# A twelve-block transformer kernel: the order in which the steps of two job streams are issued

## The edit

`ORDER` is another string. It was joined of 14 stretches from three measured orders (the old one and two that were searched), and changes from one to another at places where both have issued the same steps. Nothing else in the kernel differs. Compared step by step (a digit belongs to the step behind it), both strings have 8,123 steps; steps 1340 to 1531, 1809 to 3031, 3737 to 4173, 4775 to 5458, 6007 to 7160 and 7781 to 8123 are the same in both, and the rest, about 4,090 steps, stands in six changed stretches. The digits add up to 588 before and to 561 after. Lines of both strings, those of the changed stretches among them:

```diff
 ORDER = (
-    "vqQDDddDVdldkdddp8paglPLaDKQqDpDDLPaApgApGp7PvvdDavAkGKvvpPPP1paVVa3pgdAdaVpgdVlVPp1pA2PGvQvA4PDadvAkPGPlPvdvkV1pVa3pDDA"
-    "dLdvvDavvadavlVKpVvVPPAApGQPvvvA1PlvGvPvvdPDgkdVv9pVgAaVVVPpApGpapaDpaDLapDKQppvvpPaApDvavvaPavDkdpddDLA1PvlGpPvDvKvPvVV"
-    "vAvvVgldVvVP5PAG1pAQDPapDAGPPaPpVDVLpgAVaaVDVPppakppKDpDDdvLvp1PaApDAGvva4PavavApkGPvPdpdPvvvVdvlVvAKVvvVgVLv+P1pVgAPaVD"
...
-    "ADpkVDvAvPvvA2PvpVpaKpaappvVDvALvv6pVVDvpPaKpVpAvpvPvAvgPdgpddvV4PPAaDPQvDPvVADpAAPvGADvpLGDpaDgpVDaDVLaVpGpv3plvVvv5PvA"
...
-    "wPywwnyVxn3PzzAmnxPzmx1mzAww2mAzPywPw4nwVx1PVVVymVnxymV1nxkmDzPwwzpPaKpvpAqddPaApvgApPaPvpVadVlVmVngw2PzwdwzzVPA1PxP2mVy"
-    "DPVxnVmyDGVxnVGmy1nPkwwzz4nVAVmzwPzwzwy8nVxVPyPmAPxmnxmy2nAwwDmLzAzG1nwPwwPzx6mzzVy1PVVVxnVmyxnVmyPDwwPnAmzzPwnAwAwPPzx7"
...
-    "Xp2MvYvNXYvM1NXaMZdWW2MvZpW1NaWWaZXpZZp2MvYvpv1NvXkdvdMvXdlYMpWWvMvvNWpYNvZWgZ4NWvX9MZZZvdYglvp3NaXpYMrrXNMYKWNpZrZpWPAb"
-    "PrrvrrrrarrdVPrprAvPrkVGkPpAcpa1PabVspAvvsNpZspaMZZpQavYWggcvgWcgcWGcXcNvDpdYMdNXYMaNX1MZZNWWDMZ1pZZaWpYWWpavXNvpdvlY3Mv"
...
-    "sA2PAPVKgAgavgcAgPPVccVVcGcvgqvVpdGVpaGvpavpPvaPvPdpdDlPvPvpVpapVaDVapDLApLPvVvpAvvAvPPVpVPv5pVVVaVpVVaVPapPpVGv6pVVdDvk"
-    "GvVv1PvA1PPPRDvApRVVR1pPBaRKRpRRRaRRPRRapRRCpBSPv1pvvASAvVPvSPPAVpvGVPGpCAGaCVGpaCCaCVPpApKPvvAPVvADvpPapVPaVApDGVpVDVGv"
...
-    "VaVPVVpVcpDdVlPavPgpAPvAgcApPPacVKVPVVpVpcdvPVgPpAaPcApAPPcVavckVVcVvPcAPvsdpAPaPpVGPrrrbrDrpArDPrdrrVaPVpAPVpAdpVacbvPs"
-    "vpVspapvsPaVPpAsPvAsgpApgPPgacVDvPLVVgpVVpagpVPvPcgAPApAPPcVaVPVvVpgVpapvPVgPcALPAcApPPacVVPVvDVpgVplcVPPpAaPvgcApAPPcVa"
...
+    "vdDqDddldkqQdddplVDaL2pDaKQDdDDPpPagA1pgApLkpvGvD3PaAGvvVvpPaPKPg1paVAd5pagVdVdVPpAppvPlAlvda4PDAGQPGkvd5PvvD1PkVDpLVaAd"
+    "dDdvvlavdpavvaK1pVVvVP1PAApvvGkPvAlvG3PvQvvdPgPVvV9pgADDaDLaaVVaVPppppDapAppKDDDLDpQvvpPaAapaPaKpAPkdvvdvvdlGGvdlpvvPvPv"
+    "VVAvvvgVVvVkPA6PApDagDPApGpPaGaPPVpVDpAQLDppaaVKVVPpApvdDDDvpPaALvvapavGPvaLAG4pkPvDPdpvvPvVvVAvKVvVvVgPvVA1pgaVAVDPVApV"
...
+    "APvAApvDpLaPVDpDVaDDpaLKpAvvvvVDV7pv+pPaKpVpAvpvPvAvgPdgpddvV4PPAaDPQvDPvVADpAAPvGADvpLGDpaDgpVDaDVLaVpGpv3plvVvv5PvAvpV"
...
+    "wwnyVxn3PzzAmnxPzmx1mzAww2mAzPywPw4nwVx1PVVVymVnxymV1nxkmDzPwwzpPaKpvpAqddPaApvgApPaPvpVadVlVmVngw2PzwdwzzVPA2PPxPPVmyVx"
+    "nVmVyxGDnmVyDw2nGwzzVnVA1mzPwzwzwy8nVxVPPyAmxPmxnmyww1nzAzmAnwPwkPwzzDxLz8mVVVyGPVxnmyxVnmyVDwPwPnzAzmPwwAnPwAPzzKVzxVVV"
...
+    "M1NXaMZdWW2MvZpW1NaWWaZXpZZp2MvYvpv1NvXkdvdMvXdlYMpWWvMvvNWpYNvZWgZ4NWvX9MZZZvdYglvp3NaXvMpYrXNMYWW1NZrZprKbPrrprArprrrr"
+    "rPdavVrrPAPcpPQAbV2PpAVaavGpsvGNMZpZappkZasvggWsWccggWcvYcDcDDv1NXYMNpXYMNXZZaMWWNMpakdZZZaWWppWYpvNvXvgY2MvLNvXvadMYdX1"
...
+    "gcAgPPVccVVcGcvgqvVpdGVpaGvpavpPvaPvPdpdDlPvPvpVpapVaDVapDLApLPvVvpAvvAvPPVpVPv5pVaDVVpVVPaVpVaPVDpGvVVdvvGvV6pVPkA3PPvA"
+    "PRvRRppBaRRRRRRRRpRRPaRVPCapBpvAvvvpVPSAPPAPvvVppVaPSKAVSpCCCaCCaVvGGGGPpApPAAPAPpapaPppSVvvvVVGVVVvgGpGappa2paPPPpPPp5p"
...
+    "APvAgcApPPacVKVPVVcppaVcVPvPAcgPApAvpdPPkVcVVVcaPvAPAcvspaPdPVpDrrbrrPDrrrpAVrPraPcAVPVApbpaVpvvPspapVpVaPdPvApvsPApgApP"
+    "gPsaVpgVavPgVVcgspVpVaPPvAscgPApAvpPPgaVVcVVPppVapVPvPAvdDclPALDcPALPgVcVgVPVcpVapVPvPApgPAcApPPaVdcVVVpKvpPgkaPGAvDAcgP"
...
```

More of the change, by code:

```diff
@@ L2840 @@
 ORDER = (
-    "vqQDDddDVdldkdddp8paglPLaDKQqDpDDLPaApgApGp7PvvdDavAkGKvvpPPP1paVVa3pgdAdaVpgdVlVPp1pA2PGvQvA4PDadvAkPGPlPvdvkV1pVa3pDDA"
-    "dLdvvDavvadavlVKpVvVPPAApGQPvvvA1PlvGvPvvdPDgkdVv9pVgAaVVVPpApGpapaDpaDLapDKQppvvpPaApDvavvaPavDkdpddDLA1PvlGpPvDvKvPvVV"
-    "vAvvVgldVvVP5PAG1pAQDPapDAGPPaPpVDVLpgAVaaVDVPppakppKDpDDdvLvp1PaApDAGvva4PavavApkGPvPdpdPvvvVdvlVvAKVvvVgVLv+P1pVgAPaVD"
-    "AVVApAVpdKDPpVpaaDPkpVVDaVLpapDVKVpVvVvGpLVa4pdPDpbArdrpKrdrlrPrrrGPrrrPrrArPArAPrArrPrrPaPVdvVPcApbPsaDVsVApAVsADpVDsvp"
@@ L2845 @@
[L2845 to L2852, removed]
@@ L2853 @@
-    "vkpSapSvppaVApqdaddlpaSdgVpavGSvPGaPAgPvCAvdkgPdKVCdVPPlAvvpGpdapaPaGpAGCvGCvVaCGCvvCpaPvkpa1pvppadqdapvddVpaGpagvCaVPgA"
-    "1PQlvvPgBRDPRRdPdAkdAv3pvpRaVpaPRaRRRpDRDLPvPvRaRVRDPdlvv1pdRAaPvkVpRdRPDaDpRDLDvppaapRARRvKpdapdaVgARvCaPBgPVSPAvKPvVSg"
-    "DPdSSlv9pvSpapaPaGA1pAGCvGCvaGPCGvdvGpaCvkpa1pvvpdCaVpdGVpvGCvCvCvgV+VPgpQADdaPvPvDPpDvAVpAAGPvgAlvpGLVpaVdDpVGaapVp1PvP"
-    "ADpkVDvAvPvvA2PvpVpaKpaappvVDvALvv6pVVDvpPaKpVpAvpvPvAvgPdgpddvV4PPAaDPQvDPvVADpAAPvGADvpLGDpaDgpVDaDVLaVpGpv3plvVvv5PvA"
@@ L2857 @@
[L2857 to L2864, removed]
@@ L2865 @@
-    "vdVl1PgVvpVa4pVVagKnVPz1PmAzPzAwyPww6nxAmyPxnVy2nmzzdVnxVVmz1PwzwzVPmAyPwwVnwPyVxnPVVGymDnVGxzDz4nVAVmzPx4mzzPDwyLw1mVGn"
-    "wPywwnyVxn3PzzAmnxPzmx1mzAww2mAzPywPw4nwVx1PVVVymVnxymV1nxkmDzPwwzpPaKpvpAqddPaApvgApPaPvpVadVlVmVngw2PzwdwzzVPA1PxP2mVy"
-    "DPVxnVmyDGVxnVGmy1nPkwwzz4nVAVmzwPzwzwy8nVxVPyPmAPxmnxmy2nAwwDmLzAzG1nwPwwPzx6mzzVy1PVVVxnVmyxnVmyPDwwPnAmzzPwnAwAwPPzx7"
-    "mVKzzVyVV1PxnV+1PymAnx1mynwPzVwzDVVpVaApAVVDVVVVvpVVpaVVVVVVgvpaVVVP1pAvPadnVdVmVzPDzzPAVywPwPdwlALVxPGnVdGmyPxgAnmyAnPx"
@@ L2869 @@
[L2869 to L2872, removed]
@@ L2873 @@
-    "7NvvvaZpMvaZWaZppvYvpv2NvvvWvpvYDvWpKNvgXvvgv8pYvapMrrrbrprXrrNrrrMrrprZrpaXcvpbaMspWdvdaZW1MksNsWpWpvWpagpgZcaXgcvcvgcc"
-    "vpMZaZpapvaYppvXavMvgXMNvWvgpYWMgNWpYpWNpZWpZX6NvvvaZpv4MaZaZpYpvvXNvvpYvMvNXvvMY1NkWvpZWZP1pAPvgvvVPgQv2pAa2pGprrPrbrrd"
-    "dpraPprArprarPdrlrrrvcAdvvbpVspapaVskvsNMZppZaZggcvYWgcgcDlcvDcWWvpNaXppvaaYpMvpXvNgvMY2NXvaMZgZ1NWWvDpgZMLZZpGpWYp7NWWD"
-    "Xp2MvYvNXYvM1NXaMZdWW2MvZpW1NaWWaZXpZZp2MvYvpv1NvXkdvdMvXdlYMpWWvMvvNWpYNvZWgZ4NWvX9MZZZvdYglvp3NaXpYMrrXNMYKWNpZrZpWPAb"
@@ L2877 @@
-    "PrrvrrrrarrdVPrprAvPrkVGkPpAcpa1PabVspAvvsNpZspaMZZpQavYWggcvgWcgcWGcXcNvDpdYMdNXYMaNX1MZZNWWDMZ1pZZaWpYWWpavXNvpdvlY3Mv"
-    "lgvNXgaMY1NXMWZW2MDZvNgWpLWWppZXp2MZdZYpvXNvMYvX3MaNWWvMYpWNaZWZ2NWaXZpZZMvYppv1NvXvvvpYMvDvNvXMYKNW1pWZZPvA2PgvVPvDgvPA"
-    "vDVGPpAapPrVpAprprdbrNrrrrZaapkrrMvkrZprvprarZpcapbvY8NsDWLsWWsXpgYMgNXgcGYcNMZZvNagXvMZccWcZWZvpMaYpWWdpWavXp1NvaMYddvl"
-    "pXldvgMNXvMYaNWDgWkZMZvKpgW1NWWpZXppZZp3MvYdvXNvaMvYpXNMYkWNWMZaZ4NaWWWpZXp5MZZvYvpvvXNvvpYvMvXvNpYMvNWZgWZPvvAgPvvpVa+V"
@@ L2881 @@
[L2881 to L2884, removed]
@@ L2885 @@
-    "aCGKCsCCsVPpAD1PvAgPVagDvAgDcgAccPcVcvpPaVGpVLaVpvGakqVPaGpPvpvPgvPPvvgpVgVpVpApdPdVpAdlvAPdvPvakVpvPaVaDVVKpVVPVVpvV5Pv"
-    "vpvVvGvpVvVvGv4pVVPvA1PgLPRRPRvBRPvRgRRRRRAvAPRRRpRVCVPBaPSApPrSrvPrpbrrpSrrprVrarPAvaprrprvprGVaDAcpvGVpaGCbvsGCCCsCVPp"
-    "sA2PAPVKgAgavgcAgPPVccVVcGcvgqvVpdGVpaGvpavpPvaPvPdpdDlPvPvpVpapVaDVapDLApLPvVvpAvvAvPPVpVPv5pVVVaVpVVaVPapPpVGv6pVVdDvk"
-    "GvVv1PvA1PPPRDvApRVVR1pPBaRKRpRRRaRRPRRapRRCpBSPv1pvvASAvVPvSPPAVpvGVPGpCAGaCVGpaCCaCVPpApKPvvAPVvADvpPapVPaVApDGVpVDVGv"
@@ L2889 @@
[L2889 to L2892, removed]
@@ L2893 @@
-    "GLpaVpVGalV1PdA2PapRRRpVBKRRPvPRRvR1pRvRAvRRVRRPvPAPCBDVApSKvpPSapVSaPPaPpGpGCvAAGvpVvGVvCvCCCvVPpAdpPapVaPAakppPvAkvPvv"
-    "VpApVaVpaVpDvDpDdLPaGddpVlaGaGplPavPLvPPapVpVavVpAVaPvAvApPvPVpVVPVvVvPvvVgVDVV8PVGVVvGV8PvAvPPRDRRVPBRR1pRRRRdRAKRRPRRv"
-    "CAPBvSvvVgSVPPAvPSPVpvPaApGVvpGaGpvaAGCaVCvkgCvCdCkgVPpgAppvpPadAdpVaaKQDDpaPvvDaPAPVpaVpvGVpLVavGAvPVDdGpvPpPvvPvPvgVVl"
-    "vAvPvVpAVAvKdPvvPvkVglvVpVPVaVvpVVvpaVvpaVgvPaPpgVvGpgVVpGVvPpA1PaPRRRpBRRRRRRRAdaRRRRVCPBPkSVPpSAaPVdPASPaVPvAPdpvAVpVG"
@@ L2897 @@
-    "GaCGCGCaCvCpVQD+PavVvPAVPA5PVVpAVvPdplVvPvdvvV8PgDAPAvDkvLv8plAGPvPvDvvV7PgVVvVpvVaKppvaPavdVgpvPpAgakvPgpApAvpPaPpVVaVV"
-    "ap1PavvpVaVPavPpApPavAvApPvPV3PVVVpVvPvvvV8PgAPAvAPvPv1pVVVV1PvvPvAvgPAvPpVGPaQdpddpvlavpavPavgAvgpdPVgpkpAVvpPapAVaVapD"
-    "PavvpDVpaaPvVp3PavADvPLAlpAPvPpVV5PvvvvVgVVPvvv2pdVkdd2PvAvPvADvgAPvPpVVPaVvKVvpdVlpapvaVgPaPvpAvgPdAgpApkPvPpVadPpprrrb"
-    "prrprrarrcavpbspvpaspvpaspvpaspvdpasgpvVpgacvgVcpgpagpvgdpacvgpgpapgvVpagcvlpcgaccccppvdcVgkpacvpcavcVcvspPadPpAprrrrbrP"
@@ L2901 @@
-    "ArrrprAPPcVpaVVbpVvsPPsAapAsPPspVPDQvgsPAgVPcAVapPvaVgpAcVcDPvgpVpapvPaVgPpAPvAgpApPPacVVPvVgVpDVpapdVPavPpAgPvLApgAPGPc"
-    "VaVPVVpVcpDdVlPavPgpAPvAgcApPPacVKVPVVpVpcdvPVgPpAaPcApAPPcVavckVVcVvPcAPvsdpAPaPpVGPrrrbrDrpArDPrdrrVaPVpAPVpAdpVacbvPs"
-    "vpVspapvsPaVPpAsPvAsgpApgPPgacVDvPLVVgpVVpagpVPvPcgAPApAPPcVaVPVvVpgVpapvPVgPcALPAcApPPacVVPVvDVpgVplcVPPpAaPvgcApAPPcVa"
-    "VpKvpVgVdaPPAcAkPPpVDvpgPpAcaavPAKDvPAAcVVcDAcvAspPaVPdPdDpLAVprVrrPbdrrpVarDPrrvrVcpVbspaVpVvsGpapvspapVspVaVvsgPvpVgpV"
@@ L2905 @@
-    "agcVVpvGpagVcgPpAvgpVPLVPADPVAaGcVApKvGPVKpGPgPVPlcADgapvPAaAPAcVDpVDAcLPgcAVPvPgpAVpVpaPavpVgcdvPgpVpVacVcDVvGpcakvccVV"
-    "cVvspPadpVpVrparVrKpVrvGpVapdPvprAVpaVPPbArrPVAdprGvrVpaGcAvPbVaspGpvLsPDPsVPpApsPsgAaagvAPAgPVgVcAclPgApVgcPpAVcVcvaPgp"
-    "VpvPagcVcVpVpvVpGapcaKDvDpgVpgpavcVgpVdPavkpDVLcVgcVvpVGcaVcvPVcAvVspPaPApVAGPrrVpArGVpaDrPGPbKPpVrPDpArvPrPRaRDpvrRPRRB"
-    "prRRRPRaACcBVPASDvpVPSPASpVPPAapVvpaGbPsLPAGPVDpvGsPaGApsVPGvPAsGPVPASgCVgCsPPASPVPApVCCpPpAGaPvGPVpAgaPKgPVvPGACVgPpGCa"
@@ L2909 @@
-    "GACVgCCGCgCgCCCVSPpApPaPRvPRRgBRRpRRpRARvCgPBaSpApvSVPgPVSpAaPSvPVgPASGPVPAGPVGPAPGVPAGPVPGAPVGPAGPVPAGPVPGApVpGapvPaPvA"
-    "PVPGAPVcAVcccccccccccccCvsCCCCCCCCCCCCCVS")
+    "vdDqDddldkqQdddplVDaL2pDaKQDdDDPpPagA1pgApLkpvGvD3PaAGvvVvpPaPKPg1paVAd5pagVdVdVPpAppvPlAlvda4PDAGQPGkvd5PvvD1PkVDpLVaAd"
```

(22 more changed lines are left out.)

39 lines of the change are left out of this document (added).

## What the kernel has to compute

```python
x = x + _L0_xattn_ref(_layernorm(x, axis=-1), ctx_768, ...)      # cross attention to the context
x = x + _L0_attn_ref(_layernorm(x, axis=-1), ...)                # linear attention and a feed-forward
x = x + _L0_ffn_ref(_layernorm(x, axis=-1), ...)                 # 16 experts, 4 of them per token
x = x + _L1_xattn_ref(ctx_768, _layernorm(x, axis=-1), mask_BxS2_bk0, ...)
x = x + _L1_attn_ref(_layernorm(x, axis=-1), ...)
x = x + _L1_ffn_ref(_layernorm(x, axis=-1), ...)
x = x + _L2_xattn_ref(_layernorm(x, axis=-1), ctx_768, ...)
x = x + _L2_attn_ref(_layernorm(x, axis=-1), ...)
x = x + _L2_ffn_ref(_layernorm(x, axis=-1), ...)
x = x + _L3_xattn_ref(_layernorm(x, axis=-1), ctx_768, ...)
x = x + _L3_attn_ref(_layernorm(x, axis=-1), ...)
x = x + _L3_ffn_ref(_layernorm(x, axis=-1), ...)
return x
```

## Baseline

| | |
|---|---|
| time, median of 3 runs | 2558.8 us |
| the three runs beside the span of the profiled execution | 2561.77, 2552.28, 2558.80 us; span 2557.4 us |
| TensorE matmul (PE) | 2254.9 us, 88% |
| TensorE weight load (PEld) | 1506.9 us, 59% |
| VectorE (DVE) | 1746.6 us, 68% |
| ScalarE (ACT) | 1368.6 us, 54% |
| GpSimd (POOL) | 774.0 us, 30% |
| chain of waits: PE / DVE / ACT / issue / POOL | 57 / 25 / 8 / 4 / 3% |

### Its profile

One profiled execution on the slowest core, in us unless ns is written; L12 is line 12 of the kernel. 1 busy time (PEld: TensorE's weight loads), 2 busy tenths in 40 slices (PEclk: granted clock), 3 DMA queues, 4 the chain that ended last, 5 costly groups with the idle time before them and its releaser, 6 DMA issues.

```text
span 2557.4 us, 62072 instructions
## 1 busy us (share of the span) xinstructions
PE 2254.9 (88%) x26420; PEld 1506.9 (59%) x26556; DVE 1746.6 (68%) x4832; ACT 1368.6 (54%) x2287; POOL 774.0 (30%) x676
## 2 busy tenths in 40 slices
...
DMA packets 50452, 84.14 MB, mean 33 GB/s; under 512 B 9536, under 2 KB 24768, under 8 KB 49792
## 3 DMA queue, kind: packets, MB, share of 16 engines
...
## 4 chain that ended last, share of the span: by engine, by line
PE 57%; DVE 25%; ACT 8%; issue 4%; POOL 3%; DMA 1%; SPq 1%; another core or an unknown queue 0%; DVEq 0%; POOLq 0%; ACTq 0%
PE psum L946 6%; PE psum L908 5%; PE psum L904 5%; PE psum L1606 3%; PE psum L463 2%; DVE c_L3x_most L1726 2%; PE psum L1699 2%; DVE c_L2x_mx L2081 2%; PE psum L1984 2%; DVE c_L2x_p L2087 1%; PE psum L471 1%; PE psum L1395 1%; PE psum L1976 1%; PE psum L773 1%; PE psum L778 1%
## 5 line engine op out<-in xcount | busy, mean ns | idle before, releaser
L893 POOL TENSOR_TENSOR c_L3f_h<-c_L3f_h,c_L3f_spread 128x512 f32<-128x512 f32 x96 | 121.3, 1283 | 188.8 <-DMA c_L3f_spread<-scratch 103.1
L471 PE MATMUL psum<-halves_held 128*128 128x512 bf16 x454 | 131.0, 403 | 14.0 <-issue 9.8
L936 DVE TENSOR_TENSOR c_L3f_h<-c_L3f_h,psum 128x512 f32<-128x512 f32 (+1 forms) x112 | 75.9, 682 | 76.5 <-PE psum L908 52.0
L922 ACT ACTIVATE c_L3f_h<-psum 128x512 f32<-128x512 f32 (+1 forms) x112 | 65.5, 594 | 110.2 <-PE psum L904 99.1
L946 PEld LDWEIGHTS psum<-weights,c_L3f_h 128*128 128x128 f32 (+1 forms) x896 | 108.1, 193 | 19.3 <-issue 15.3
L946 PE MATMUL psum<-weights,c_L3f_h 128*128 128x128 f32 (+1 forms) x896 | 112.9, 279 | 0.0
L904 PE MATMUL psum<-c_L3f_xT,weights 128*128 128x512 f32 x208 | 107.4, 601 | 0.0
L908 PE MATMUL psum<-c_L3f_xT,weights 128*128 128x512 f32 x208 | 107.4, 603 | 0.0
L471 PEld LDWEIGHTS psum<-halves_held 128*128 128x128 bf16 x588 | 54.3, 102 | 74.8 <-issue 35.1
L893 POOL TENSOR_TENSOR c_L0f_h<-c_L0f_h,c_L0f_spread 128x512 f32<-128x512 f32 x64 | 82.5, 1313 | 50.4 <-DVE c_L0f_h L936 39.2
L1606 PE MATMUL psum<-c_L3x_qx,c_L3x_kT 32*128 32x256 f32 x512 | 77.1, 427 | 21.1 <-DVE c_L3x_most L1726 17.4
...
## 6 DMA issues: line engine op xcount, KB each, us to landing
...
```

Of the source, the lines that this page charges most:

```text
L471: nc.tensor.matmul(j.psum[:, bank, :], j.half["ident"], j.half["take"], start=True, stop=True)
L893: nc.gpsimd.tensor_tensor(h, h, j.m["spread"][:, f, :], ALU.mult).then_inc(*j.up("mixed"))
L922: nc.scalar.activation(j.m["h"][P - rows:P, f, :], j.psum[0:rows, 1 + 2 * f % 3, 0:j.tok], ACT.Silu).then_inc(*j.up("silu"))
```

## Forecast, written ahead of the run

The prediction took TensorE to bound the kernel, so an order could win only its idle and lower-clock time. From 2558.8 us it took 21 for idle time and 1 for warming matmuls: 2537 us, range 2510 to 2563.

## Measured

New time over old: 0.9952, so close to no change.

| | before | after |
|---|---|---|
| median | 2561.46 us (5 runs, 2552.28 to 2562.28) | 2546.95 us (5 runs, 2543.48 to 2556.73) |
| ratio after / before | | 0.9952 (95% interval 0.9931 to 0.9973) |
| profiled span | 2557.4 us | 2545.6 us |
| mean granted clock of that run | 0.971 | 0.971 |

What follows compares the result with a forecast made beforehand.

Steps and rivals of the forecast that it cites:

- What bounds the kernel: Whole kernel: TensorE, busy 2254.9 of 2557.4 us; an order can win only its 302.5 us idle and lower-clock time.
- The step that failed: Changed half of the steps: of 151 us idle time, about 129 us in reach, a sixth goes, 21 us.
- The warming matmuls: Digits summing to 588 before, 561 after: 27 fewer at 403 ns, 11 us of TensorE, mostly idle time, counted 1 us.
- The opening: First three 50 us windows: 24.3, 7.3, 11.9 us idle; 21.8 us is the first context's landing, which no order removes.
- The rival: In-order queues block the other context; fewer warming matmuls drop two windows' clock, 17 us: 2576 us; slower by over 0.5%: 0.11.

## Review

### Why the prediction was right, and which of its terms were not

The prediction was 2537 us (2510 to 2563), with faster by over 0.5% as likeliest. Measured were 2546.95 us against 2561.46 and a ratio of 0.9952: inside the range, on the right side, and just short of the 0.5%. The range also holds the time of the kernel before, so lying in it says little; what was right is the direction and what bounds the kernel.

**What bounds the kernel.** "TensorE's idle time and its low clock are all that an order can win." That held where it was taken apart. In the last changed stretch (steps 7161 to 7780, 213.2 us before, 202.4 after) TensorE stood idle for 6.7 us less, and the other 4 us came with its clock, which was 0.98 on average before and 1.00 after. No engine had less work: VectorE, ScalarE and GpSimd were busy as long as before to within 0.5%.

**The main cause of the gain** is that stretch. With its new order alone and all else old the kernel took 2546.07 us against 2557.34, 0.43% less. Nearly half of it lies in one step: VectorE's four short instructions that split the maxima stood behind an instruction of the other context that sets off a multiply on GpSimd. Two of the four then ran 1.24 and 1.12 us beside GpSimd in place of 0.18 and 0.20, TensorE waited 1.88 us for them, and its clock fell for the next matmuls. With that step alone moved ahead in the old order, the 30 steps around it took 11.8 us in place of 16.9. The prediction had no term for this; it took waits as gaps that another context's matmuls fill, while here the wait itself went, because the instruction that caused it got short. The other half, among it a wait of 3.00 us for a norm of the other context that runs beside GpSimd too, was read from the traces and not tested. The first changed stretch (steps 1 to 1339) alone gave 2551.04 us, 0.25% less by the medians and 0.32% by the ratio.

**The step that failed** is the estimate of what goes: half of the idle time is 151 us, 129 in reach, "a sixth goes, 21 us". A sixth was chosen without a row behind it, and TensorE's idle time fell by 7.1 us, not 21. The step also took the unchanged half of the kernel as keeping its times. The changed stretches gained 28.6 us in the traces, more than the estimate, and the unchanged ones lost 16.5. With the four changed stretches between the first and the last alone, the kernel did not gain at all (2558.83 against 2557.34 us, ratio 1.0005), since two unchanged stretches behind them took 134.8 and 189.6 us in place of 129.0 and 183.7.

**The warming matmuls.** "27 fewer are 11 us of TensorE, most of it idle time, so 1 us." How much is saved was not measured by itself, and the term had a side that the prediction did not see. In dense groups of small matmuls TensorE stops at certain counts of its own instructions, whichever instruction stands there. With 21 warming matmuls fewer ahead, such counts fell on other instructions of the stretch 4775 to 5458: one stop of 2.15 us appeared in the middle of a dense group, another grew from 0.5 to 2.3 us, all of them together from 2.6 to 6.9 us, and the clock fell behind the new one, 1.7 us more. The stretch took 189.9 us in place of 183.7. With 21 matmuls of one column put back at a place where TensorE waits anyway, and the new order otherwise kept, the stops were back at 2.5 us, the stretch took 185.5 us and the kernel 2538.92 us, ratio 0.9932. That this is near the 2537 us of the prediction is luck: the prediction was not of that kernel and had no such term.

**The opening.** "24.3, 7.3 and 11.9 us idle, of which 21.8 are the landing of the first context." The landing (the load that TensorE's first matmul waits for) stayed, at 21.5 us, as said. Idle time in these three windows of 50 us fell from 43.5 to 39.2 us.

**The rival** ("steps that come too early block the other context, and fewer warming matmuls lower the clock, 2576 us") did not come about as a whole: the mean granted clock is 0.971 in both profiled runs. That fewer warming matmuls cost time was right in one place, by their count first and by the clock behind the stop second.

**What stays open.** The other unchanged stretch (3737 to 4173: 129.0 us before, 135.2 after) took 132.5 us with the 21 matmuls added. Most of its loss is the clock. TensorE was idle for 21.2 us before and 21.9 after, but the granted clock was 1.00 and 0.96, and 0.04 x 135.2 is 5.4 us (stage, length, busy time of PE, granted clock, DMA share, GB/s), before:

```profile
1162.40:1291.40 129.00, 107.85 (x1764) 1.00 0.05 13
```

and after:

```profile
1150.60:1285.80 135.20, 113.27 (x1847) 0.96 0.04 13
```

With the old order there and clocks of 0.97 to 0.99, three other traces have 129.6 to 130.9 us, so a part of this varies by itself. Another part of the loss is at its start: VectorE ends the changed stretch ahead of it 11.8 us earlier than before, and two steps later only 9.5 us, so that stretch's 4.4 us were partly VectorE running ahead. Why the clock was lower was not settled.
